# Relative scores of a mixture-of-experts attention: one matmul per query position in four column groups, in place of one wide product per query tile

## The chip, the cores and the metric

The kernel runs on one core of one Trainium2 chip. The metric is the device time of one execution in microseconds (us), lower is better.

## The reference, cut to what matters

64 sequences of 81 tokens (49 image patches and 32 text tokens, 256 features) pass through a patch embedding, a causal attention with 16 heads, and a block with a mixture of attention experts and a mixture of feed-forward experts. The change lies in the mixture of attention experts, with 8 experts, 128 features per head and a table of 129 relative positions:

```python
q = (einsum('bsd,edh->bseh', x, q_w) + q_b) * HD ** -0.5
k = x @ k_w + k_b
scores = einsum('bqeh,bkh->beqk', q, k)                 # per sequence and expert 81 x 81
rel_s = einsum('bqeh,rh->beqr', q, rel_table)
rel_idx = clip(pos[None, :] - pos[:, None], -64, 64) + 64
scores = scores + take_along_axis(rel_s, rel_idx, axis=-1)
p = softmax(scores)
```

The feed-forward part after it (`_moe_ffn`) has 16 experts, 128 hidden features and two experts chosen per token.

## The kernel before, in words

The sequences are worked in 16 groups of four (`NB = 4`, `GT = 324` tokens). A loop body handles the attention and the expert attention of group g (and the first part of group g + 1), and beside it the feed-forward experts of group g - 1. That second stream is cut into 32 units, "up" and "down" of each of 16 experts, each six matmuls of 324 columns. `fill(n)` in an engine's program means: the next n units are done here. The order of everything on every engine, and where units are put in, is written out by hand; `SR_FILLS` gives the units inside the stage of the relative scores. All waits are on semaphores.

The stage that the change touches, in the order of TensorE's program:

- L725: the queries of expert e for all four sequences, 128x324, one bank each. ScalarE copies them to `qeT[128, sequence, expert*81 + position]` (L1013).
- `s2_scores(b)` (L741): per sequence the 648 rows (expert, position) are cut into six tiles of 108. A tile is the stationary operand, and `krel[:, b, :]` is the moving one: 81 keys of the sequence and, next to them, the relative table widened to 161 columns. So each tile gives 108 x 242, of which 161 are the relative scores, unshifted. Two tiles share a bank. ScalarE (L1021) copies two of three such banks to `sr`, VectorE (L1403) the third.
- SyncE's queue then stores the 161 relative columns of `sr` to DRAM (`rel_store`, L423, one DMA of 108 partitions x 6 x 644 B per sequence) and loads them back skewed, 81 of 161 per row, to `relb` (`rel_back`, L410, six DMAs per sequence, `PIECES`). Ahead of that it loads `moa_ow` into `turns` (L418), and in between it stores and reloads the gates (L430, L434).
- VectorE, for sequence 0, adds `relb` (L1440), takes the row maximum (L1441) and subtracts it (L1442). For sequences 1 to 3 GpSimd adds (L1152) and subtracts (L1157), VectorE takes the maximum (L1408). ScalarE takes the exponential (L1029), VectorE the sum (L1413) and scales by the gate over the sum (L1420 to L1422).
- TensorE meanwhile transposes the gates (`gates1_transposed`, L782; ScalarE copies them out, L1049), computes `patches(g + 1)` (L479, two chunks of 12 matmuls) into banks `pa[0]` and `pa[1]`, spreads the gates to rows (L802), and then waits in `p2_transposes(0)` (L752) for the first finished softmax. Per sequence follow transposes, a unit, the product with the values (L763), a unit, and later the output product with `moa_ow` (L771).

fp32 matmuls stand in the trace as two records each. L652 and L660 in the first attention (`y1_product`) are the one place where this kernel uses four column groups: weights of 32 columns go to `into[32 * j:32 * j + 32]` with j as the innermost loop.

Of the kernel before, what the change touches and what calls it, by code (L numbers as in the profile page):

```python
# [27 lines left out]
D = 256  # L28
# [16 lines left out]
KW = T + RW  # L45
# [6 lines left out]
FIRST_STEPS, BODY_STEPS = 2, 37  # L52
FILL_PROJ, FILL_LN = 2, 6
SR_FILLS = (0, 1, 1, 1)


PIECES = [(e, q, (e * T + q) // PT, (e * T + q) % PT, min(T - q, PT - (e * T + q) % PT))
          for e in range(EA // 2) for q in range(T) if q == 0 or (e * T + q) % PT == 0]
# [15 lines left out]
def build(nc, A, out):  # L74
    ctx = ExitStack()
    with ctx:
# [70 lines left out]
        krel = sb("krel", [128, NB, KW])  # L147
# [6 lines left out]
        sr_q8 = sb("sr", [128, NB, NP, KW])  # L154
        sr = sr_q8[0:PT]


        q8 = sr_q8[:].rearrange("p b e t -> p (b e t)")[:, 0:DC * HR * GT].rearrange("p (c b h) -> p c b h", c=DC, b=NB)

        normed1 = sr_q8[0:TT].rearrange("p b e t -> p (b e t)")[:, 0:NT * D].rearrange("p (n d) -> p n d", n=NT)  # L160
# [53 lines left out]
        rel_dram = nc.dram_tensor("rel_scratch", [NB, EA * T, RW], F32, kind="Internal")  # L214
# [23 lines left out]
        rel_out = [signal(f"rel_out{b}", 16) for b in range(NB)]  # L238
        relb_in = [signal(f"relb_in{b}", 16 * len(PIECES)) for b in range(NB)]
# [21 lines left out]
        sr_ps = signal("sr_ps", 3 * NB)  # L261
# [24 lines left out]
        sr_act = signal("sr_act", 2 * NB)  # L286
# [26 lines left out]
        sr_dve = signal("sr_dve", 2 * NB)  # L313
# [12 lines left out]
        s2_add = signal("s2_add", NB - 1)  # L326
# [22 lines left out]
        def _(sp):  # L349
# [27 lines left out]
            def body(g, do_b, do_next):  # L377
# [26 lines left out]
                def rel_back(b):  # L404

                    sp.wait_ge(rel_out[b].sem, rel_out[b].at(g, 16))
                    for e, q, tile, row, rows in PIECES:
                        skewed = bass.AP(tensor=rel_dram, offset=(b * EA * T + e * T + q) * RW + T - 1 - q,
                                         ap=[[RW - 1, rows], [EA // 2 * T * RW, 2], [1, T]])
                        sp.dma_start(relb[row:row + rows, b, tile:tile + NP // 2 + 1:NP // 2, :],  # L410
                                     skewed).then_inc(relb_in[b].sem, 16)

# [4 lines left out]
                sp.wait_ge(qe_ps.sem, qe_ps.at(g, EA))  # L417
                sp.dma_start(turns[:, :], A["moa_ow"]).then_inc(moa_ow_in.sem, 16)  # L418
                def rel_store(b):

                    sp.wait_ge(sr_act.sem, sr_act.at(g, 2 * b + 2))
                    sp.wait_ge(sr_dve.sem, sr_dve.at(g, 2 * b + 2))
                    sp.dma_start(rel_dram.ap()[b].rearrange("(i p) r -> p i r", p=PT),  # L423
                                 sr[:, b, :, T:KW]).then_inc(rel_out[b].sem, 16)

                fill(SR_FILLS[0])
                rel_store(0)
                rel_store(1)
# [3 lines left out]
                rel_back(0)  # L432
# [3 lines left out]
                fill(SR_FILLS[1])  # L436
                rel_store(2)
                rel_back(1)
                fill(SR_FILLS[2])
                rel_store(3)  # L440
                rel_back(2)
                fill(SR_FILLS[3])
                rel_back(3)
# [13 lines left out]
            for b in range(NB):  # L457
                sp.wait_ge(rel_out[b].sem, 16 * G)
# [4 lines left out]
        def _(pe):  # L463
# [67 lines left out]
            def body(g, do_b, do_next):  # L531
# [165 lines left out]
                if not do_b:  # L697
                    pe.wait_ge(w_late.sem, W_LATE)
                    pe.wait_ge(const_done.sem, 1 + NB)
# [27 lines left out]

                def s2_scores(b):

                    for j in range(3):  # L730
                        n = 3 * b + j
                        if n < 3:
                            pe.wait_ge(qe_act.sem, qe_act.at(g, EA - 2 + n))
                        elif n >= 4:
                            before, part = (n - 4) // 3, (n - 4) % 3
                            if part == 1:
                                pe.wait_ge(sr_dve.sem, sr_dve.at(g, 2 * before + 2))
                            else:
                                pe.wait_ge(sr_act.sem, sr_act.at(g, 2 * before + part // 2 + 1))
                        for i in range(2):  # L740
                            last = mm(pa[n % 4][0:PT, i * KW:(i + 1) * KW],  # L741
                                      qeT[:, b, (2 * j + i) * PT:(2 * j + i + 1) * PT], krel[:, b, :],
                                      start=True, stop=True)
                        last.then_inc(sr_ps.sem, 1)

                def p2_transposes(b):
                    pe.wait_ge(p2_dve.sem, p2_dve.at(g, b + 1))
                    for i in range(2):
                        if b == 0 and do_next:
                            pe.wait_ge(u_act.sem, u_act.at(g + 1, i + 1))  # L750
                        for j in range(NP // 2):
                            last = nc.tensor.transpose(pa[i][0:T, j * PT:(j + 1) * PT], sr[:, b, NP // 2 * i + j, 0:T],  # L752
                                                       ident[0:PT, 0:PT])
                        last.then_inc(p2T_ps.sem, 1)
# [30 lines left out]

                fill(SR_FILLS[0])
                s2_scores(0)
                fill(SR_FILLS[1])
                s2_scores(1)
                gates1_transposed()  # L790
                s2_scores(2)
                pe.wait_ge(g1T_act.sem, g1T_act.at(g, 1))
                fill(SR_FILLS[2])
                s2_scores(3)
                fill(SR_FILLS[3])

                if do_next:
                    pe.wait_ge(sr_act.sem, sr_act.at(g, 2 * NB - 1))
                    patches(g + 1, (0,))
                pe.wait_ge(sr_act.sem, sr_act.at(g, 2 * NB))  # L800
                pe.wait_ge(gates_in.sem, gates_in.at(g, 16))
                mm(pa[3][0:PT, 0:NB * NP], gate_rows[:, :], ident[0:NB * NP, 0:NB * NP],  # L802
                   start=True, stop=True).then_inc(gp_ps.sem, 1)
                if do_next:
                    patches(g + 1, (1,))
                pe.wait_ge(sr_dve.sem, sr_dve.at(g, 2 * NB))
# [75 lines left out]
        def _(act):  # L882
# [45 lines left out]
            def body(g, do_b, do_next):  # L928
# [74 lines left out]
                if not do_b:  # L1003
# [5 lines left out]
                A_(krel[:, :, 0:T], pa[1][:, 0:GT].rearrange("p (b t) -> p b t", b=NB), ACT.Identity,  # L1009
                   bias=moa_kb[:, 0:1]).then_inc(k2_act.sem, 1)  # L1010
                for e in range(EA):
# [3 lines left out]
                       bias=moa_qb[:, e:e + 1]).then_inc(qe_act.sem, 1)  # L1015

                def s2_out(b):

                    for j in (0, 2):
                        act.wait_ge(sr_ps.sem, sr_ps.at(g, 3 * b + j + 1))  # L1020
                        A_(sr[:, b, 2 * j:2 * j + 2, :], pa[(3 * b + j) % 4][0:PT, 0:2 * KW].rearrange("p (i k) -> p i k", i=2),  # L1021
                           ACT.Copy).then_inc(sr_act.sem, 1)

                def s2_soft(b):
# [4 lines left out]
                    A_(sr[:, b, :, 0:T], sr[:, b, :, 0:T], ACT.Exp).then_inc(s2_exp.sem, 1)  # L1029
# [12 lines left out]
                fill(SR_FILLS[0])  # L1042
                s2_out(0)
# [538 lines left out]
```

## Time and profile before

| | us |
|---|---|
| median of three runs | 1970.33 |
| lowest and highest | 1962.97 and 1973.93 |
| the profiled execution | 1973.15 |
| its span from first to last instruction | 1971.3 |
| TensorE busy | 1847.0 (94%) |
| VectorE, ScalarE, GpSimd busy | 1150.8 (58%), 783.4 (40%), 366.8 (19%) |

A busy time is the time in which at least one instruction of the engine runs. Matmuls are pipelined, so the mean duration of one is more than the distance from one to the next; the distance is read from start times. "Idle before" is time in which the engine stood still ahead of an instruction, and the name behind it is what ended that. DMA share is the mean busy share of the core's 16 DMA engines.

### The profile page before, as it was taken

The page shows a single profiled execution, that of the slowest core. Times are in us where ns is not written, and L with a number is a line of the kernel's source. Part 1 is how long each engine was busy: PE and PEld are TensorE (multiplying, and loading weights), DVE is VectorE, ACT ScalarE, POOL GpSimd, SP SyncE. Part 2 cuts the span into 40 slices and gives each one's busy share as a digit, 9 for nine tenths or more (in the row PEclk, how much of TensorE's full clock was granted, in tenths as well). Part 3 has the DMA queues.
Part 4 walks back from the last instruction along what each step waited for, and adds up shares of the span by engine and source line. Part 5 has one row for each costly group of instructions (what it writes and reads, how often), then busy time and mean ns, then how long its engine had stood idle before and what let it go on. Part 6 is the DMA issues. An engine that isn't in the chain of part 4 may idle for free.

```text
span 1971.3 us, 40610 instructions
## 1 busy us (share of the span) xinstructions
PE 1847.0 (94%) x15072; PEld 1527.9 (78%) x15072; DVE 1150.8 (58%) x3027; ACT 783.4 (40%) x1697; POOL 366.8 (19%) x342
## 2 busy tenths in 40 slices
PE   6689999999999999999999999999999999999987
PEld 5567878787787878778787887878778787787867
DVE  3637565574755647565574756557565574756544
ACT  2234443344433434443444434434443344434432
POOL 1112121121302112120211312113120211302110
PEclk8589999999999999999999999999999999999998
DMA  3322312233131232313223231222313123231222
GB/s 106 93 73 70 97 46 78 61 82 84 50 110 32 75 83 81 94 46 89 56 76 83 76 94 41 81 66 75 92 49 96 46 76 83 74 93 31 76 61 61
DMA packets 154126, 144.74 MB, mean 73 GB/s; under 512 B 70753, under 2 KB 141802, under 8 KB 149866
## 3 DMA queue, kind: packets, MB, share of 16 engines
q1 hardware_dynamic: 152042, 136.84, 26.1%
q10 hardware_dynamic: 1920, 5.31, 0.8%
q8 instruction: 152, 2.49, 0.5%
q14 instruction: 12, 0.10, 0.0%
HBM read 109.60 MB, written 32.51 MB: 72 GB/s over the span
## 4 chain that ended last, share of the span: by engine, by line
PE 66%; issue 16%; DVE 8%; POOL 3%; ACT 3%; DMA 2%; SPq 1%; POOLq 0%; DVEq 0%; ACTq 0%
PE pa L771 7%; PE pa L725 6%; PE pa L741 6%; PE pa L626 3%; PE p_acc L564 3%; PE pa L514 3%; PE p_up L550 3%; PE pa L763 3%; PE pa L639 3%; PE p_up L551 3%; PE p_up L552 3%; PE pa L526 2%; PE p_acc L566 2%; PE p_acc L567 2%; PE pa L479 2%
## 5 line engine op out<-in xcount | busy, mean ns | idle before, releaser
L1297 DVE SCALAR_TENSOR_TENSOR gated<-p_up,ff_b,gate 128x324 f32<-128x324 f32 x256 | 141.3, 552 | 229.3 <-PE p_up L552 223.1
L564 PE MATMUL p_acc<-hid_hi,w_hi 128*128 128x324 f32 x512 | 198.3, 387 | 12.0 <-DVE hid_lo L1265 11.1
L550 PE MATMUL p_up<-xn_hi,w_hi 128*128 128x324 f32 x512 | 186.5, 364 | 0.0
L937 ACT ACTIVATE hid_hi<-gated 128x324 fp32r<-128x324 f32 x256 | 120.5, 471 | 166.0 <-DVE gated L1297 93.8
L1142 POOL TENSOR_TENSOR scores_room<-scores_room,s2max 108x486 f32<-108x486 f32 x128 | 128.5, 1004 | 293.1 <-DVE s2max L1354 293.1
L771 PE MATMUL pa<-turns,ctxT 128*108 128x256 f32 x768 | 175.3, 382 | 1.7 <-ACT ctxT L1038 1.7
L741 PE MATMUL pa<-krel,qeT 128*108 128x242 f32 x768 | 168.3, 369 | 0.0
L1265 DVE SCALAR_TENSOR_TENSOR hid_lo<-gated,hid_hi 128x324 fp32r<-128x324 f32 x256 | 152.4, 595 | 17.6 <-ACT hid_hi L937 17.6
L1152 POOL TENSOR_TENSOR sr<-sr,scores_room 108x486 f32<-108x486 f32 x48 | 56.3, 1174 | 568.0 <-DMA scores_room<-rel_scratch 568.0
L551 PE MATMUL p_up<-xn_hi,w_lo 128*128 128x324 f32 x512 | 161.0, 314 | 0.0
L552 PE MATMUL p_up<-xn_lo,w_hi 128*128 128x324 f32 x512 | 160.0, 313 | 0.0
L566 PE MATMUL p_acc<-hid_hi,w_lo 128*128 128x324 f32 x512 | 159.5, 311 | 0.0
L567 PE MATMUL p_acc<-hid_lo,w_hi 128*128 128x324 f32 x512 | 159.2, 311 | 0.0
L771 PEld LDWEIGHTS pa<-turns,ctxT 128*108 128x108 f32 x768 | 130.8, 174 | 32.6 <-issue 3.1
L1126 POOL TENSOR_TENSOR rstd<-vareps,neg_half 108x3 f32<-108x3 f32 (+1 forms) x48 | 48.6, 1013 | 573.5 <-DVE vareps L1208 370.4
L741 PEld LDWEIGHTS pa<-krel,qeT 128*108 128x108 f32 x768 | 130.8, 173 | 25.2
L1403 DVE COPY sr<-pa 108x484 f32<-108x484 f32 x64 | 42.2, 659 | 172.3 <-PE pa L741 172.3
L725 PE MATMUL pa<-nT,turns 128*128 128x324 f32 x512 | 142.2, 436 | 0.0
L970 ACT ACTIVATE p1T<-pa 81x432 f32<-81x432 f32 x192 | 94.8, 524 | 88.6 <-PE pa L639 88.1
L564 PEld LDWEIGHTS p_acc<-hid_hi,w_hi 128*128 128x128 f32 x512 | 96.7, 189 | 41.1 <-issue 14.0
L725 PEld LDWEIGHTS pa<-nT,turns 128*128 128x128 f32 x512 | 96.0, 190 | 39.6
L1021 ACT ACTIVATE sr<-pa 108x484 f32<-108x484 f32 x128 | 73.5, 574 | 102.9 <-PE pa L741 102.8
(170 smaller groups left out, 3769.8 us busy)
## 6 DMA issues: line engine op xcount, KB each, us to landing
gate<-gate_scratch SPq DMA_DIRECT2D x224, 162.0 KB, 3.3
rel_scratch<-sr SPq DMA_DIRECT2D x64, 407.5 KB
turns<-moa_qw_in SPq DMA_DIRECT2D x16, 1024.0 KB, 6.6
turns<-moa_ow_in SPq DMA_DIRECT2D x16, 1024.0 KB, 4.8
xT<-x_in SPq DMA_DIRECT2D x16, 588.0 KB, 5.1
turns<-alibi_in SPq DMA_DIRECT2D x16, 410.1 KB
scores_room<-rel_scratch SPq DMA_DIRECT2D x128, 51.3 KB
out<-src ACTq DMA_DIRECT2D x16, 324.0 KB
```

Source lines behind the costliest of these rows:

```text
L550: mm(up, w1_hi[:, e, c, :], xn2_hi[:, c, :], start=(c == 0), stop=False)
L551: mm(up, w1_lo[:, e, c, :], xn2_hi[:, c, :], start=False, stop=False)
L552: last = mm(up, w1_hi[:, e, c, :], xn2_lo[:, c, :], start=False, stop=(c == DC - 1))
L564: mm(p_acc[m][:, 0:GT], w2_hi[:, e, cols], hid_hi[:, e % 2, :], start=(e == 0), stop=False)
L566: mm(p_acc[m][:, 0:GT], w2_lo[:, e, cols], hid_hi[:, e % 2, :], start=False, stop=False)
L567: last = mm(p_acc[m][:, 0:GT], w2_hi[:, e, cols], hid_lo[:, e % 2, :], start=False, stop=False)
L725: last = mm(pa[i][:, 0:GT], moa_qw[:, c, e, :], nT[:, c, :], start=(c == 0), stop=(c == DC - 1))
L741: last = mm(pa[n % 4][0:PT, i * KW:(i + 1) * KW], qeT[:, b, (2 * j + i) * PT:(2 * j + i + 1) * PT], krel[:, b, :], start=True, stop=True)
L771: mm(dst, ctxT[:, e, t * TT:(t + 1) * TT], moa_ow[:, e, :], start=(e == 0), stop=False)
L1142: nc.gpsimd.tensor_tensor(s1[:, b % 2, c], s1[:, b % 2, c], s1max[:, b % 2, c].unsqueeze(2).broadcast_to((PT, NP, T)), ALU.subtract).then_ ...
L1265: V.scalar_tensor_tensor(hid_lo[:, e % 2, :], gated[:, e % 2, :], 0.0, hid_hi[:, e % 2, :].bitcast(F32), ALU.max, ALU.subtract).then_inc(h ...
L1297: V.scalar_tensor_tensor(gated[:, e % 2, :], p_up[e % 2][:, 0:GT], ff_b1[:, e:e + 1], gate[:, e % RING, :], ALU.add, ALU.mult).then_inc(hi ...
```

## The change: what it does

The relative scores are no longer a part of the wide product. For each query position q there is one matmul: the stationary operand is the 32 columns (4 sequences x 8 experts) of `qeT` at that position, which lie 81 elements apart, and the moving operand is the 81 columns of the widened table that belong to q, so that the result is already shifted. Positions are dealt to four column groups of 21, 21, 21 and 18, and four banks take six, six, six and three positions of each group. ScalarE copies out banks 0 and 2, VectorE banks 1 and 3, to `rel_rows[32 * j + (sequence, expert), position * 81 + key]`. One DMA per bank stores it to DRAM in the order (sequence, expert, q, k), and once all four have landed, one DMA per sequence loads `relb` and `moa_ow` is loaded after them.

The key scores are matmuls of 81 columns, six per bank and sequence, and stay in PSUM; VectorE adds `relb` from there (`s2_add`) for all four sequences, and GpSimd no longer adds. The gates are transposed ahead of the stage and TensorE waits for their copy. The units in the stage are `(0, 3, 1)`: none, three after the key scores, one after the patches. `patches` chunk m waits for `s2_add(m)`, and the first transposes wait for all four `s2_add`.

```diff
-SR_FILLS = (0, 1, 1, 1)
+RJ = 4
+RQ = -(-T // RJ)
+PER_BANK = 512 // T
+SR_FILLS = (0, 3, 1)
+REL_BANKS = [(i, min(PER_BANK, RQ - i), len([j for j in range(RJ) if RQ * j + i < T])) for i in range(0, RQ, PER_BANK)]
...
-        rel_dram = nc.dram_tensor("rel_scratch", [NB, EA * T, RW], F32, kind="Internal")
+        rel_dram = nc.dram_tensor("rel_scratch", [NB, EA, T, T], F32, kind="Internal")
...
+                sp.wait_ge(g1T_act.sem, g1T_act.at(g, 1))
...
+                for n, (first, count, groups) in enumerate(REL_BANKS):
...
+                    sp.dma_start(bass.AP(tensor=rel_dram, offset=first * T, ap=[[RQ * T, groups], [T * T, 32], [1, count * T]]),
+                                 rel_rows[0:32 * groups, first * T:(first + count) * T]).then_inc(rel_out.sem, 16)
                 sp.wait_ge(gates_out.sem, gates_out.at(g, 16))
                 sp.dma_start(gate_rows[:, :], ...).then_inc(gates_in.sem, 16)
+                sp.wait_ge(rel_out.sem, rel_out.at(g, 16 * len(REL_BANKS)))
+                for b in range(NB):
+                    sp.dma_start(relb[:, b], rel_dram.ap()[b].rearrange("e q k -> (e q) k").rearrange(
+                        "(i p) k -> p i k", p=PT)).then_inc(relb_in[b].sem, 16)
+                sp.dma_start(turns[:, :], A["moa_ow"]).then_inc(moa_ow_in.sem, 16)
...
+                def rel_scores(n):
+                    first, count, groups = REL_BANKS[n]
+                    for i in range(count):
+                        for j in range(groups):
+                            q = RQ * j + first + i
+                            last = mm(pa[n][32 * j:32 * j + 32, i * T:(i + 1) * T],
+                                      qeT[:].rearrange("p b (e t) -> p (b e) t", t=T)[:, :, q],
+                                      rel_table[:, T - 1 - q:2 * T - 1 - q], start=True, stop=True)
+                    last.then_inc(rel_ps.sem, 1)
                 def s2_scores(b):
...
+                    for i in range(NP):
+                        last = mm(pa[b][0:PT, i * T:(i + 1) * T], qeT[:, b, i * PT:(i + 1) * PT],
+                                  k2T[:, b * T:(b + 1) * T], start=True, stop=True)
...
+                gates1_transposed()
+                pe.wait_ge(qe_act.sem, qe_act.at(g, EA))
+                pe.wait_ge(g1T_act.sem, g1T_act.at(g, 1))
                 fill(SR_FILLS[0])
+                for n in range(len(REL_BANKS)):
+                    rel_scores(n)
+                for b in range(NB):
+                    s2_scores(b)
                 fill(SR_FILLS[1])
+                pe.wait_ge(gates_in.sem, gates_in.at(g, 16))
+                mm(p_up[1][0:PT, 0:NB * NP], gate_rows[:, :], ident[0:NB * NP, 0:NB * NP], ...)
+                if do_next:
+                    for m in range(DC):
+                        pe.wait_ge(s2_sum.sem, s2_sum.at(g, m + 1))
+                        patches(g + 1, (m,))
+                pe.wait_ge(gp_dve.sem, gp_dve.at(g, 1))
                 fill(SR_FILLS[2])
+                pe.wait_ge(s2_sum.sem, s2_sum.at(g, NB))
...
+                def s2_add(b):
+                    dve.wait_ge(sr_ps.sem, sr_ps.at(g, b + 1))
+                    dve.wait_ge(relb_in[b].sem, relb_in[b].at(g, 16))
+                    V.tensor_tensor(sr[:, b], pa[b][0:PT, 0:NP * T].rearrange("p (i t) -> p i t", i=NP), relb[:, b],
+                                    ALU.add).then_inc(s2_sum.sem, 1)
...
+                fill(SR_FILLS[0])
+                rel_out_of(1)
+                rel_out_of(3)
                 fill(SR_FILLS[1])
+                s2_add(0)
+                s2_top(0)
+                dve.wait_ge(gp_ps.sem, gp_ps.at(g, 1))
+                V.tensor_copy(gate_pairs[:, :, :], p_up[1][0:PT, 0:NB * NP].rearrange("p (b i) -> p b i", b=NB)
+                              ).then_inc(gp_dve.sem, 1)
+                s2_add(1)
                 s2_total(0)
                 s2_factor(0)
                 s2_top(1)
+                s2_add(2)
+                s2_add(3)
```

ScalarE's program in the stage becomes: copy of the gates, `rel_out_of(0)`, `rel_out_of(2)`, three units, exponential of sequence 0, `hidden(g + 1)`, one unit; the small exponential of the gates moves ahead, between the query copies.

## Rows read from the trace of the kernel before

**Rows 1.** The page: busy time of the engines, and the chain that ended last.

```profile
PE 1847.0 (94%) x15072; PEld 1527.9 (78%) x15072; DVE 1150.8 (58%) x3027; ACT 783.4 (40%) x1697; POOL 366.8 (19%) x342
PE 66%; issue 16%; DVE 8%; POOL 3%; ACT 3%; DMA 2%; SPq 1%; POOLq 0%; DVEq 0%; ACTq 0%
```

**Rows 2.** Groups by form on PE: weights, moving form, count | busy, mean ns | idle.

```profile
L741 PE MATMUL pa<-krel,qeT 128*108 128x242 f32 x768 | 168.3, 369 | 0.0
...
L752 PE MATMUL pa<-ident,sr 108*81 108x108 f32 x384 | 52.2, 267 | 38.0 <-DVE sr L1422 31.7 <-ACT normed_room L890 5.8 <-issue 0.3
...
L660 PE MATMUL pa<-p1T,ones_pair 81*32 81x81 f32 x2048 | 50.4, 240 | 0.0
...
L857 PE MATMUL p_acc<-ff_gw,gated 128*108 128x16 f32 x192 | 20.7, 247 | 0.9 <-ACT gated L1086 0.9
```

**Rows 3.** The chain in order of time, 1040 to 1072 us: start, us, what.

```profile
1041.94 2.45 PE pa L741 x12
1044.39 0.14 PE p_acc L564
...
1045.29 2.45 PE pa L741 x12
1047.74 0.66 PE p_up L782 x8
1048.40 2.63 PE pa L741 x12
...
1055.25 1.99 PE pa L479 x12
```

**Rows 4.** Timeline of PE: start, us, line, out<-moving,weights, count, idle before.

```profile
998.07 0.77 PE L652 MATMUL pa<-p1T,ctxT 81*32 81x81 f32 x32
998.66 0.75 PE L660 MATMUL pa<-p1T,ones_pair 81*32 81x81 f32 x32
...
1041.78 2.61 PE L741 MATMUL pa<-krel,qeT 128*108 128x242 f32 x12
...
1059.88 0.50 PE L752 MATMUL pa<-ident,sr 108*81 108x108 f32 x3 [0.16 <-issue]
...
1065.40 0.78 PE L752 MATMUL pa<-ident,sr 108*81 108x108 f32 x6 [1.44 <-DVE sr L1422]
```

**Rows 5.** Timelines of ACT, DVE and SyncE's queue in the same stage.

```profile
1041.98 0.53 ACT L1013 ACTIVATE qeT<-pa,moa_qb 128x324 f32<-128x324 f32 x1 [0.56 <-PE pa L725]
...
1048.44 0.43 ACT L1049 ACTIVATE nT<-p_up 8x324 f32<-8x324 f32 x1
...
1056.22 0.61 ACT L1029 ACTIVATE sr<-sr 108x486 f32<-108x486 f32 x1 [0.40 <-DVE sr L1442]
...
1054.13 0.67 DVE L1440 TENSOR_TENSOR sr<-sr,scores_room 108x486 f32<-108x486 f32 x1 [1.06 <-DMA scores_room<-rel_scratch]
...
1048.38 0.33 SPq L423 DMA_DIRECT2D rel_scratch<-sr  x1
...
1051.43 0.71 SPq L410 DMA_DIRECT2D scores_room<-rel_scratch  x2
```

**Rows 6.** The page's DMA issues: KB each, us from issue to landing.

```profile
gate_scratch<-g_rows SPq DMA_DIRECT2D x16, 20.2 KB, 1.5
```

**Rows 7.** Windows: engines, then PEclk, DMA share and GB/s of each stretch.

```profile
1044.50:1045.50 1.00, 1.00 (x8) 0.97 (x7) 0.31 (x3) 0.73 (x3) 0.00 (x0) 1.00 1.01 418
1046.50:1047.50 1.00, 1.00 (x7) 0.72 (x5) 0.47 (x1) 0.22 (x1) 0.00 (x0) 1.00 0.81 237
...
1063.50:1064.50 1.00, 0.46 (x4) 0.18 (x2) 0.93 (x3) 0.48 (x2) 1.00 (x1) 1.00 0.40 79
...
1049.00:1050.00 1.00, 1.00 (x6) 0.84 (x5) 0.00 (x0) 0.57 (x1) 0.00 (x0) 1.00 0.58 157
```

**Rows 8.** PE's timeline in the last group, and the window behind that stall.

```profile
1884.95 0.75 PE L752 MATMUL pa<-ident,sr 108*81 108x108 f32 x6 [3.14 <-DVE sr L1422]
...
1885.70:1889.10 3.40, 3.40 (x12) 2.77 (x10) 2.07 (x4) 1.47 (x4) 1.49 (x2) 0.52 0.59 147
```

More of the change, by code:

```diff
@@ L237, in build @@
         txt_in = signal("txt_in", 16 * DC)
-        rel_out = [signal(f"rel_out{b}", 16) for b in range(NB)]
-        relb_in = [signal(f"relb_in{b}", 16 * len(PIECES)) for b in range(NB)]
+        rel_out = signal("rel_out", 16 * len(REL_BANKS))
+        relb_in = [signal(f"relb_in{b}", 16) for b in range(NB)]
         gates_out = signal("gates_out", 16)
@@ L403, in body @@
                         sp.dma_start(hT[:, c, :, NPATCH:T], A["txt"][g + 1, :, c]).then_inc(txt_in.sem, 16)
[L404 to L411, printed above, removed]
                 fill(2 + 2 * NB)
@@ L456, in _ @@
             sp.wait_ge(out_free.sem, 16 * (G + 1))
-            for b in range(NB):
-                sp.wait_ge(rel_out[b].sem, 16 * G)
+            sp.wait_ge(rel_out.sem, 16 * len(REL_BANKS) * G)
             sp.wait_ge(gates_out.sem, 16 * G)
@@ L726, in body @@
                     last.then_inc(qe_ps.sem, 1)
-                def s2_scores(b):
[L730 to L744, printed above, removed]
+                def rel_scores(n):
[7 more added lines that the diff above has]
+                    last.then_inc(rel_ps.sem, 1)
+                def s2_scores(b):
+                    if b % 2 == 0:
+                        pe.wait_ge(rel_act.sem, rel_act.at(g, b // 2 + 1))
+                    else:
+                        pe.wait_ge(rel_dve.sem, rel_dve.at(g, b // 2 + 1))
+                    for i in range(NP):
+                        last = mm(pa[b][0:PT, i * T:(i + 1) * T], qeT[:, b, i * PT:(i + 1) * PT],
+                                  k2T[:, b * T:(b + 1) * T], start=True, stop=True)
+                    last.then_inc(sr_ps.sem, 1)
                 def p2_transposes(b):
@@ L1015, in body, with rel_out_of @@
                        bias=moa_qb[:, e:e + 1]).then_inc(qe_act.sem, 1)
[L1017 to L1022, printed above, removed]
+                    if e == 1:
+                        act.wait_ge(less_dve.sem, less_dve.at(g, 1))
+                        A_(gexp[0:T, 0:NB * (EA + 1)], less[0:T, 0:NB * (EA + 1)], ACT.Exp).then_inc(gexp_act.sem, 1)
+                def rel_out_of(n):
+                    first, count, groups = REL_BANKS[n]
+                    act.wait_ge(rel_ps.sem, rel_ps.at(g, n + 1))
+                    A_(rel_rows[0:32 * groups, first * T:(first + count) * T], pa[n][0:32 * groups, 0:count * T],
+                       ACT.Copy).then_inc(rel_act.sem, 1)
                 def s2_soft(b):
@@ L1400, in body, with rel_out_of @@
                 dve.wait_ge(lg_dve.sem, lg_dve.at(g, 1))
[L1401 to L1408 removed]
+                def rel_out_of(n):
+                    first, count, groups = REL_BANKS[n]
+                    dve.wait_ge(rel_ps.sem, rel_ps.at(g, n + 1))
+                    V.tensor_copy(rel_rows[0:32 * groups, first * T:(first + count) * T],
+                                  pa[n][0:32 * groups, 0:count * T]).then_inc(rel_dve.sem, 1)
@@ new lines, in s2_add @@
+                def s2_add(b):
[3 more added lines that the diff above has]
+                                    ALU.add).then_inc(s2_sum.sem, 1)
+                def s2_top(b):
+                    dve.wait_ge(s2_sum.sem, s2_sum.at(g, b + 1))
+                    last = V.tensor_reduce(s2max[:, b, :], sr[:, b], AX.X, ALU.max)
+                    if b == 0:
+                        step(g, last)
+                        V.tensor_tensor(sr[:, 0], sr[:, 0], s2max[:, 0].unsqueeze(2).broadcast_to((PT, NP, T)),
+                                        ALU.subtract).then_inc(s2_first.sem, 1)
+                    else:
+                        last.then_inc(s2_max.sem, 1)
```

137 lines of the change are left out of this document (41 added, 96 removed).

## The prediction, made before the changed kernel was run

> **What bounds the kernel now.** The page first: TensorE (PE) is busy 94% of the span and carries 66% of the chain that ended last, with 16% "issue" and no other engine above 8% [rows 1]. So a saving counts if it shortens PE's work or a wait in which PE stands. Next the groups by form: the wide product L741 is 768 records, and PE never idled before one; the transposes L752, which wait for the softmax, had 31.7 us of waiting for L1422 in 16 groups, 2 us each [rows 2]. Last one group of sequences in order of time. I set zero at 1041.8, where the queries' matmuls end and L741 begins [rows 4]. L741 comes in four portions of 12 records, 2.45, 2.45, 2.63 and 2.45 us, 10.0 in all; the third follows the gates' 0.66; a unit of the other stream takes 0.90 (1044.39 to 1045.29); a patches chunk takes 2.0 to 2.2 [rows 3]. Sequence 0's add (L1440) starts at 12.3, on arrival of relb, and the first transposes (L752) at 18.1; the next ones come 5.5 later, after a stall of 1.44 [rows 4, 5]. In these 18.1 us PE hardly stands: the round trip through DRAM hides under L741 and three units.
>
> **The change, part by part.** I compute when the first transposes come, which by then have one more unit (0.90) behind them.
>
> *Gates first.* ScalarE's last query copy runs from 0.2 to 0.7 [rows 5]. PE does the gates' transposes (0.66, moved, not new), then waits for their copy; L782 at 1047.74 to the end of L1049 at 1048.87 was 1.15 [rows 3, 5]. PE starts the relative matmuls at 1.25, 0.6 of that idle and new.
>
> *Relative matmuls.* 81 of them, 162 records. The nearest rows are those of the first attention: 32 records of 32-column weights and 81 moving columns in four column groups take 0.59 us, 18 ns each; L660 is 50.4/2048 = 25 ns [rows 2, 4]. If the groups did not overlap, L782 prices one at 0.66/8 = 82 ns [rows 3]. I take 20, the form being the same: 3.3 us (bounds 3.0 and 13.3). Done at 4.6; banks at 2.25, 3.25, 4.25, 4.6.
>
> *Key matmuls.* 48 records with 108-column weights, 81 moving. L857, with the same weights and 16 moving, is 20.7/192 = 108 ns with its tail; L782, with 81 moving and few weights, 82 [rows 2, 3]. I take 90: 4.3 us (3.9 to 5.2), done at 8.9. Three units: 11.7. On PE alone the change is a gain: 10.0 us become 7.6 plus 0.6 idle.
>
> *Copies.* Some 0.6 us each, like L1029 and L1440 [rows 5]; banks 0 to 3 are out at 3.0, 4.0, 5.0, 5.3. No key matmul waits for them.
>
> *Stores.* Here the forecast is decided. How many DMA engines does one transfer use? A load of 128 partitions held the DMA share at 1.01 with 418 GB/s, a store of 108 rows x 6 pieces at 0.81 with 237 GB/s, the skewed pieces of 27 to 81 rows at 0.40 [rows 7]. Full, about 12/16, and at most 9/16: these are the largest numbers up to 16 that divide 128, 108 and 27, 54, 81. In the 108-row store the DRAM side was written as 108 outer, 6 inner, so the outermost written count decides. The new store has 4 (last bank 3) outermost on the DRAM side, against 128 (96) partitions; the common divisor is 4 (3). I take 4 engines, and 12 to 16 as the other end. Beside this stands the Trainium skill, "DMA: Bandwidth & Descriptors", "Why a DMA increments its semaphore by 16 and not by 1": each side's slowest dimension counts, and the transfer takes the largest number up to 16 that divides both. It is a rule against this change, and the trace's 0.81 and 1.01 agree.
>
> One engine moved 237/12 = 20 GB/s in 644 B pieces and 418/16 = 26 in 8 KB pieces [rows 7]. For 1944 B I take 22. A full bank is 32 rows per engine, 62 KB, 2.8 us; the last is 31 KB, 1.5. All queue on the same engines: 3 x 2.8 + 1.5 = 10.0 us (bounds 8.4 and 11). The first is issued at 3.0; from issue to landing a small store takes 1.5 [rows 6], and 1048.38 to the busy window from 1049 shows about 1 us before data moves [rows 5, 7]. All landed at 3.0 + 1.5 + 10.0 = 14.5. SyncE waits for that; behind this wait in its queue stand the relb loads, moa_ow (moved there from the stage's start) and the gate loads of the units, none of which is needed before relb is. The gates' rows, stored and loaded in the same queue, arrive late too; PE's wait for them begins at 11.7 and ends near 14.7, inside the longer one.
>
> *Loads of relb.* Before, six pieces per sequence took SyncE 2.85 to 7 us to issue; now one DMA. The last pieces of sequence 0 were issued from 1051.43 in 0.71, so the last at about 1051.8, and L1440 began at 1054.13, 2.3 later [rows 5]. One whole transfer has 54 rows per engine instead of 18, some 0.8 more: 3.2. relb(0) lands at 17.7, the others 1.3 apart, then moa_ow, 8 us before its use.
>
> *Behind the add.* VectorE is free from 12.1 (up to then its part of the three units). s2_add(0) 17.8 to 18.4, and only then may PE compute patches(0). VectorE continues: maximum, subtract, gates' copy, s2_add(1) to 20.6, sum 21.4, factors 22.5, maximum(1) 23.2, s2_add(2), s2_add(3) to 24.5, each pass 0.66 [rows 5]. PE: patches 18.5 to 22.8, a unit 23.7, then it waits for the last add: first transposes at 24.5, less the unit 23.6. Before 18.1: **5.5 us later**. PE stands 6.4 us from 12 to 18.4 and 0.8 at the end.
>
> *Given back.* GpSimd's adds before the second transposes vanish, but ScalarE's copy of the unit now comes ahead of the second exponential; I get the second transposes 4.75 after the first instead of 5.5: -0.8.
>
> *Clock.* A stall of 3.14 us in the last group was followed by 3.4 us at a granted clock of 0.52, the 1.2 GHz level [rows 8]. A 6.4 us stall should bring that on in every group: 1.7 lost, of which 0.8 goes into the wait for the last add. +1.0 (0 to 3).
>
> **Sum.** 14 middle groups x (5.5 - 0.8 + 1.0) = 80; the first has no units to hide behind and stalls already (+6.5 - 0.8 + 0), the last has no patches (+6.7, +1): 13.4. Together +94 on the profiled 1973.15, whose span is 1971.3; the median lies 3 below it: 1970 + 94 = 2064, **2065 us**.
>
> **The rivals.**
>
> *A, stores are spread over 12 to 16 engines.* For it: the SBUF side has 128 partitions, and nothing in the trace shows a four-engine transfer. Against it: the shares above. Then a bank takes 0.9 us, all stores have landed at 8.0, relb(0) at 11.1, under VectorE's units; s2_add(0) starts at 12.1, PE waits 0.75 before patches and 0.5 before the transposes, which come at 18.75 - 0.9 = 17.85, and -0.8 behind. About -1 x 14, and nearly nothing in the first and last groups: 1956. Decision point: stores landed before 9.0 leave relb hidden; each us beyond costs one per group, 16 in all. Where PE's saving counts fully (2.4 - 0.6 more per group) 1930 is the floor.
>
> *B, the weight loads are slow.* The 32 columns lie 324 B apart; every row of the trace has contiguous ones. At twice the price (2 x 26 ns) the matmuls take 8.6 us. With spread stores relb(0) lands at 15.7, PE gets through its units at 17 and the transposes come at 24.1: +4.3 per group, 2040. On top of narrow stores it delays the last store by 1.3: 2085. The Trainium skill, "SBUF — State Buffer", its note on cachelines, gives 16 B lines and a penalty for each access that crosses one, so fp32 at a step over four elements pays; it is about such weights, and no row here shows it.
>
> *C, the change does not do what it says, the column groups do not overlap:* 13.3 us of matmuls, relb(0) past 21: about 2120.
>
> **How the numbers follow.** A run can tell 0.5%, about 10 us. Narrow stores 0.54 (2065; own range 2030 to 2100), A 0.26, of it 0.20 faster by over 0.5% and 0.06 within, B alone 0.10, B with narrow stores 0.07, C 0.03. So faster 0.20, same 0.06, slower 0.74. The range 1948 to 2100 takes in most of A and leaves out C and the far ends.
>
> **What would show it.** The DMA share while the stores run: near 0.25 (narrow) or 0.75 and more (A). The time from the first store's issue to s2_add(0): 14.8 or 8 to 9. PE's idle time before L802's and L479's successors: 6 us and more per group, released by relb loads, with PEclk 5 in slices behind it. Relative matmuls: distance 20 ns, or 50 and more (B, C). VectorE's time from the first to the fourth add: 6.7. The prediction is wrong if PE's busy time falls and no wait takes its place, or if it stands in the relative matmuls themselves.

## The result, and the profile after

| | us |
|---|---|
| the changed kernel, median of four runs | 2154.57 (2149.81 to 2159.67) |
| the kernel before, four runs beside it | 1967.90 (1962.97 to 1973.93) |
| ratio, 95% interval | 1.094 [1.0917, 1.0963] |
| the profiled execution, its span | 2149.81, 2148.0 |

Slower by 187 us. The forecast was 2065, in a range that ended at 2100: the direction was right, the size was half of what came. TensorE's mean granted clock was 0.930 of full speed (before 0.977). The page's busy times and chain:

```profile
PE 1894.8 (88%) x17664; PEld 1590.2 (74%) x17664; DVE 1140.6 (53%) x3034; ACT 725.3 (34%) x1601; POOL 305.5 (14%) x294
...
PE 66%; DMA 10%; issue 10%; DVE 6%; ACT 5%; POOL 2%; SPq 1%; DVEq 0%; POOLq 0%; ACTq 0%
PE pa L763 8%; DMA rel_scratch<-sr 7%; PE pa L713 6%; PE pa L614 4%; PE pa L627 3%; PE pa L502 3%; PE p_acc L552 3%; PE p_up L538 3%; PE pa L514 3%; PE p_up L539 3%; PE p_up L540 2%; DMA scores_room<-rel_scratch 2%; PE pa L722 2%; PE pa L640 2%; PE p_acc L554 2%
```

PE was busy 94% of the span and is busy 88% [rows 1]; DMA went from 2% of the chain to 10%, and 7% is one name, the stores of the relative scores. PE's groups by form show where it stood (weights, moving form, count | busy, mean ns | idle before):

```profile
L467 PE MATMUL pa<-xT,tok_w 128*128 128x196 f32 x384 | 108.9, 468 | 53.6 <-DVE sr L1394 46.4 <-DMA xT<-x_in 7.2
L614 PE MATMUL pa<-qeT,sr 64*108 64x81 f32 x1536 | 107.3, 290 | 37.2 <-issue 30.9 <-ACT qeT L969 6.3
L722 PE MATMUL pa<-rel_table,qeT 128*32 128x81 f32 x2592 | 55.6, 235 | 21.6 <-issue 11.8 <-ACT nT L1037 9.8
L790 PE MATMUL p_up<-ident,ctxT 24*108 24x24 f32 x32 | 6.3, 275 | 51.8 <-DMA ctxT<-gate_scratch 51.8
```

The patches and the gates' rows in the kernel before, where neither had such a wait:

```profile
L479 PE MATMUL pa<-xT,tok_w 128*128 128x196 f32 x384 | 72.5, 340 | 7.3 <-DMA xT<-x_in 7.3
L802 PE MATMUL pa<-ident,ctxT 24*108 24x24 f32 x32 | 5.8, 257 | 0.5 <-DMA ctxT<-gate_scratch 0.5
```

Two kinds of idle time are new. 98 us (46.4 and 51.8) are waits for what comes out of DRAM: patches (L467) for the first addition (L1394), and the gates' rows (L790). The other is "issue", 43 us at L614 and L722, where PE waits for nothing that the profile shows (before, 6.6 us at L626); L614, the first attention's scores, is a part that the change doesn't touch. The timeline of one group's stage: PE (start, us, line, count, idle before). Zero is now 1004.31, where the queries' matmuls end:

```profile
1004.31 0.73 PE L774 MATMUL p_up<-ident,gates 81*8 81x81 f32 x8
1005.64 2.71 PE L722 MATMUL pa<-rel_table,qeT 128*32 128x81 f32 x138 [0.61 <-ACT nT L1037]
1008.96 0.78 PE L722 MATMUL pa<-rel_table,qeT 128*32 128x81 f32 x24 [0.60 <-issue]
1009.67 4.79 PE L734 MATMUL pa<-k2T,qeT 128*108 128x81 f32 x48
...
1020.37 0.36 PE L790 MATMUL p_up<-ident,ctxT 24*108 24x24 f32 x2 [3.19 <-DMA ctxT<-gate_scratch]
1023.88 6.86 PE L467 MATMUL pa<-xT,tok_w 128*128 128x196 f32 x24 [3.16 <-DVE sr L1394]
...
1031.47 0.72 PE L744 MATMUL pa<-ident,sr 108*81 108x108 f32 x6
```

VectorE's in the same stage:

```profile
1023.09 0.67 DVE L1394 TENSOR_TENSOR sr<-pa,scores_room 108x486 f32<-108x486 f32 x1 [5.65 <-DMA scores_room<-rel_scratch]
```

SyncE's queue:

```profile
1007.38 4.25 SPq L422 DMA_DIRECT2D rel_scratch<-sr  x4
1011.76 0.46 SPq L425 DMA_DIRECT2D ctxT<-gate_scratch  x1
1020.08 2.50 SPq L429 DMA_DIRECT2D scores_room<-rel_scratch  x4
```

The stage is the forecast one, somewhat later at each step. The stores are issued from +3.1, all have landed at +15.8 (SyncE goes on at 1020.08), the first addition starts at +18.8, and the first transposes (L744) come at +27.2; before it was +18.1 [rows 4]. The windows of that stretch: engines, then PEclk, DMA share, GB/s.

```profile
1012.00:1014.00 2.00, 2.00 (x23) 2.00 (x23) 0.00 (x0) 0.00 (x0) 0.00 (x0) 1.00 0.28 100
1014.00:1016.00 2.00, 2.00 (x17) 2.00 (x17) 0.00 (x0) 0.47 (x1) 0.00 (x0) 1.00 0.27 94
1018.00:1020.00 2.00, 0.00 (x0) 0.00 (x0) 0.00 (x0) 0.00 (x0) 0.00 (x0) 1.00 0.15 43
1022.00:1024.00 2.00, 0.12 (x1) 0.12 (x1) 0.88 (x2) 0.00 (x0) 0.00 (x0) 0.60 0.89 219
1024.00:1026.00 2.00, 2.00 (x7) 2.00 (x7) 1.95 (x5) 0.61 (x1) 0.00 (x0) 0.50 1.11 303
1026.00:1028.00 2.00, 2.00 (x8) 2.00 (x8) 1.90 (x5) 0.00 (x0) 0.00 (x0) 0.50 0.97 397
1028.00:1030.00 2.00, 2.00 (x10) 2.00 (x9) 1.58 (x4) 0.74 (x2) 1.00 (x1) 0.69 0.35 130
```

While the stores run the share is 0.27, some four engines of 16, at 94 to 100 GB/s. Behind the stall the clock is at 0.50 (1.2 GHz), and the patches take 6.86 us. Lastly PE's timeline at the start of the loop body, where L614 follows the branch:

```profile
1075.70 0.60 PE L614 MATMUL pa<-qeT,sr 64*108 64x81 f32 x6
1078.68 1.08 PE L614 MATMUL pa<-qeT,sr 64*108 64x81 f32 x18 [2.38 <-issue]
...
1080.41 2.46 PE L614 MATMUL pa<-qeT,sr 64*108 64x81 f32 x24
```

Windows there:

```profile
1077.00:1078.00 1.00, 0.00 (x0) 0.00 (x0) 0.00 (x0) 0.00 (x0) 0.00 (x0) 1.00 0.00 0
1081.00:1082.00 1.00, 1.00 (x16) 1.00 (x16) 0.96 (x3) 0.40 (x1) 0.85 (x1) 0.50 0.07 18
```

PE stands 2.38 us, released by no engine and no data, and behind that the clock is at 0.50 again. The pause comes in 13 loop bodies, 2.1 to 2.7 us each, always behind the sixth record of L614. One thing moves with it: at the start of each of the 13 (within 0.3 us) there is a single packet of 16 KB of the queue whose kind the profile calls "instruction", and PE goes on 2.3 to 2.9 us after it.

### The profile page after: what moved, and what is told of

Same layout as the page of the kernel before. It is cut to its first block, busy times and chain, and to the rows that moved or that the text cites. A ratio compares the mean times of both kernels' runs of the same rounds, so it can differ in the third digit from the quotient of the medians.

```text
span 2148.0 us, 45192 instructions
## 1 busy us (share of the span) xinstructions
PE 1894.8 (88%) x17664; PEld 1590.2 (74%) x17664; DVE 1140.6 (53%) x3034; ACT 725.3 (34%) x1601; POOL 305.5 (14%) x294
## 4 chain that ended last, share of the span: by engine, by line
PE 66%; DMA 10%; issue 10%; DVE 6%; ACT 5%; POOL 2%; SPq 1%; DVEq 0%; POOLq 0%; ACTq 0%
PE pa L763 8%; DMA rel_scratch<-sr 7%; PE pa L713 6%; PE pa L614 4%; PE pa L627 3%; PE pa L502 3%; PE p_acc L552 3%; PE p_up L538 3%; PE pa L514 3%; PE p_up L539 3%; PE p_up L540 2%; DMA scores_room<-rel_scratch 2%; PE pa L722 2%; PE pa L640 2%; PE p_acc L554 2%
## 5 line engine op out<-in xcount | busy, mean ns | idle before, releaser
L538 PE MATMUL p_up<-xn_hi,w_hi 128*128 128x324 f32 x512 | 200.1, 391 | 4.6 <-DVE gate_pairs L1433 4.6
L552 PE MATMUL p_acc<-hid_hi,w_hi 128*128 128x324 f32 x512 | 190.2, 371 | 9.5 <-DVE hid_lo L1248 9.5
L539 PE MATMUL p_up<-xn_hi,w_lo 128*128 128x324 f32 x512 | 168.4, 329 | 0.0
L540 PE MATMUL p_up<-xn_lo,w_hi 128*128 128x324 f32 x512 | 166.4, 325 | 0.0
L1141 POOL TENSOR_TENSOR sr<-sr,s2max 108x486 f32<-108x486 f32 x48 | 47.9, 998 | 832.5 <-DVE s2max L1399 832.5
L467 PE MATMUL pa<-xT,tok_w 128*128 128x196 f32 x384 | 108.9, 468 | 53.6 <-DVE sr L1394 46.4
L467 PEld LDWEIGHTS pa<-xT,tok_w 128*128 128x128 f32 x384 | 104.2, 289 | 55.1 <-issue 52.1
L614 PE MATMUL pa<-qeT,sr 64*108 64x81 f32 x1536 | 107.3, 290 | 37.2 <-issue 30.9
L614 PEld LDWEIGHTS pa<-qeT,sr 64*108 64x108 f32 x1536 | 94.8, 199 | 54.5 <-issue 40.4
L552 PEld LDWEIGHTS p_acc<-hid_hi,w_hi 128*128 128x128 f32 x512 | 96.7, 189 | 32.2 <-DVE hid_lo L1248 13.4
```

The costliest lines, as they stand in the source:

```text
L467: last = mm(pa[m][:, 0:GP], tok_w1[:, c, m * 128:(m + 1) * 128], xT[:, c, :], start=(c == 0), stop=(c == PC - 1))
L538: mm(up, w1_hi[:, e, c, :], xn2_hi[:, c, :], start=(c == 0), stop=False)
L539: mm(up, w1_lo[:, e, c, :], xn2_hi[:, c, :], start=False, stop=False)
L540: last = mm(up, w1_hi[:, e, c, :], xn2_lo[:, c, :], start=False, stop=(c == DC - 1))
L552: mm(p_acc[m][:, 0:GT], w2_hi[:, e, cols], hid_hi[:, e % 2, :], start=(e == 0), stop=False)
L614: last = mm(pa[2 * (b % 2) + r][0:PT, n * T:(n + 1) * T], q8[half, c, b, i * PT:(i + 1) * PT], kT[half, c, b * T:(b + 1) * T], start=True, ...
```

## Experiments

Three suspects: the way of the scores through DRAM, the clock behind a stall, and that pause behind the branch. All kernels were timed against the kernel before on their own chip.

**The pause: the same instructions in another place.** 64 instructions that do nothing of use (16 small matmuls), once, ahead of the loop. They move all of PE's later code. "Pad" is what the text calls them.

```diff
             pe.wait_ge(w_first.sem, 32)
+            pe.wait_ge(x_in.sem, 16)
+            for _ in range(16):
+                mm(pa[0][:, 0:64], tok_w1[:, 0, 0:128], xT[:, 0, 0:64], start=True, stop=True)
             patches(0)
```

In the changed kernel:

> The changed kernel with 16 small matmuls (64 PE instructions) ahead of everything, nothing else. Theory I (instruction supply): the 2.4 us stall in the first score matmuls behind the loop's branch (12 instructions behind the branch, ended by a 16 KB instruction transfer) depends on where the code lies; shifted by 64 instructions it goes below 0.5 us in the 14 loop bodies and takes its half-clock stretch of 6.8 us with it: -4.6 us per body, 2150 becomes 2085 to 2095. Rival: the stall comes from what the change computes (more instructions in the body, a late semaphore); it stays and the time is 2150 to 2160.

The same lines in the kernel before:

> The kernel before with the same 16 matmuls ahead. Theory I: here the boundary lay 80 instructions behind the branch; shifted by 64 it comes to 16, as in the changed kernel, and the kernel before gets the 2.4 us stall and a half-clock stretch per loop body: 1968 becomes 2020 to 2040, although no line of the loop is changed. Rival (it belongs to the change): 1968 to 1975.

And 40 matmuls (160 instructions) in the kernel before, later in the study:

> The kernel before with 160 instructions on TensorE's queue ahead of the first patches, in place of the 64 that cost it 69 us. Theory (the pause behind the loop's branch depends on where the code lies, not on how much of it runs once ahead of the loop): the pause is gone again, issue ahead of the first score matmuls falls from 75 to under 25 us in all, and the time is 1965 to 1975 us. Rival (anything put ahead of the loop costs): 2035 us or more.

| | no pad | 64 instructions | 160 |
|---|---|---|---|
| before | 1968 to 1970 | 2038.3 (2028 to 2052), ratio 1.0334 [1.0285, 1.0384] | 1978.3, ratio 1.006 [1.0036, 1.0084] |
| after | 2154.6 | 2084.3, ratio 1.0583 [1.056, 1.0607] | |

The first attention's scores by form, in the changed kernel with 64:

```profile
L614 PE MATMUL pa<-qeT,sr 64*108 64x81 f32 x1536 | 89.6, 265 | 7.8 <-ACT qeT L972 6.4 <-issue 1.2
```

In the kernel before, without a pad:

```profile
L626 PE MATMUL pa<-qeT,sr 64*108 64x81 f32 x1536 | 96.4, 265 | 13.0 <-issue 6.6 <-ACT qeT L977 5.9
```

The same with 64:

```profile
L626 PE MATMUL pa<-qeT,sr 64*108 64x81 f32 x1536 | 113.7, 302 | 37.5 <-issue 31.7 <-ACT qeT L980 5.4
```

The same with 160:

```profile
L626 PE MATMUL pa<-qeT,sr 64*108 64x81 f32 x1536 | 89.6, 264 | 6.8 <-ACT qeT L980 6.4 <-issue 0.3
```

The pause goes from the one kernel and comes in the other, and goes again with 160: the place decides, not the amount. Even the spot in the program fits. In the kernel before without a pad PE shows a short wait (0.46 us in the body at 519) behind the 40th matmul record from the first of these scores on, which is 80 instructions; with 64 more ahead, the long pause comes behind the 9th, 18 instructions, in each of its 13 bodies, and again 2.2 to 2.8 us after a 16 KB packet. Where no pause follows, such a packet comes 0.3 to 0.5 us behind the scores' start all the same (seven bodies of the three kernels looked at).

As measured, taking the pause away changes the kernel after by -70.3 us, and bringing it on changes the one before by +69.2 (interval 56 to 76, since its four runs spread). In the changed kernel issue falls by 40 us (30.9 to 1.2 at L614, 11.8 to 1.9 at L722), and L614 itself by 18 (107.3 to 89.6); the wait for the gates' rows grows by 15 (51.8 to 66.7). Like against like, the change costs 115 us without the pause (2084.3 to 1969.1) and 116 with it (2154.6 to 2038.3).

The pads also cost time of their own, since they run before the first patches: the next matmuls behind the patches (L476, L488) start 5.6 us later in the changed kernel, 7.3 in the kernel before, and 16.5 with 160. This accounts for the 1978.3 of the last, which was expected at 1965 to 1975. An estimate with it taken off: the pause is worth 76 us in the changed kernel and 62 to 69 in the one before, and the change by itself costs 110 (2078.7 to 1969.1) to 117 (2078.7 to 1961.8, the kernel before with 160). So some 110 to 117 of the 187 us are the change's own, and 70 to 76 are where its code came to lie.

**The stores, cut so that each has 32 partitions as its outermost count** on both sides: one DMA per bank and column group, 15 in place of 4 (no pad).

```diff
-                    sp.dma_start(bass.AP(tensor=rel_dram, offset=first * T, ap=[[RQ * T, groups], [T * T, 32], [1, count * T]]),
-                                 rel_rows[0:32 * groups, first * T:(first + count) * T]).then_inc(rel_out.sem, 16)
+                    for j in range(groups):
+                        sp.dma_start(bass.AP(tensor=rel_dram, offset=(RQ * j + first) * T, ap=[[T * T, 32], [1, count * T]]),
+                                     rel_rows[32 * j:32 * j + 32, first * T:(first + count) * T]).then_inc(rel_out.sem, 16)
```

> The changed kernel with each bank's store cut into one DMA per column group, 32 partitions each, so that 32 and not 4 is outermost on both sides; 15 DMAs in place of 4, all data and waits the same. Narrow-store theory: the DMA share during the stores rises from 0.27 to 0.7 and more, the first add comes at 13 to 14 us behind the queries in place of 18.8, PE's stalls before patches fall from 6.3 us to 1 to 2 and patches run at full clock: -7 to -8.5 us per group, 2155 becomes 2020 to 2045. Rival (the store's time is that of writing DRAM, or SyncE's 15 issues at 0.3 us cost as much as is gained): 2110 or more.

Measured 2090.7, ratio 1.0614 [1.057, 1.0658]: 64 us less, and 46 above the upper end of what was expected. SyncE's queue in one stage (zero is 979.67):

```profile
982.75 8.16 SPq L424 DMA_DIRECT2D rel_scratch<-sr  x15
...
992.07 2.32 SPq L431 DMA_DIRECT2D scores_room<-rel_scratch  x4
```

The windows while it issues:

```profile
986.00:988.00 2.00, 2.00 (x24) 2.00 (x23) 0.00 (x0) 0.00 (x0) 0.00 (x0) 1.00 0.26 63
988.00:990.00 2.00, 2.00 (x24) 2.00 (x23) 0.00 (x0) 0.00 (x0) 0.00 (x0) 1.00 0.48 126
```

15 issues take SyncE 8.16 us, 0.54 each; the stores have landed at +12.4 in place of +15.8, and the first addition starts at +15.3. That the issuing is now what takes the time, the next run shows. The pause behind the branch was still there (31.4 us of issue).

**The stores on two queues.** The same, with the 64 instructions, and ScalarE's banks stored from ScalarE's own queue:

```diff
...
+                    act.wait_ge(rel_act.sem, rel_act.at(g, n // 2 + 1))
+                    for j in range(groups):
+                        act.dma_start(bass.AP(tensor=rel_dram, offset=(RQ * j + first) * T, ap=[[T * T, 32], [1, count * T]]),
+                                      rel_rows[32 * j:32 * j + 32, first * T:(first + count) * T]).then_inc(rel_out.sem, 16)
```

> The changed kernel with the 64 instructions ahead of the first patches, and each bank's store cut by column groups; the stores of ScalarE's banks are issued on ScalarE's own queue, those of VectorE's on SyncE's. Theory (once 16 engines can share the stores, the 15 issues of 0.54 us on one queue were what bound them, 8.2 us): in two halves the last store lands 3 to 4 us earlier, the scores are added 12 to 13 us behind the stage's start in place of 15.3, and the time is 1970 to 2000 us. Rival (each narrow store has a time of its own in the DMA engines, or ScalarE's evictions now come late): 2020 us or more.

Measured 1966.4, ratio 0.9988 [0.9976, 1.0]. That is 118 us less than the same kernel with four stores on one queue: all that the change cost by itself. A window while the stores run:

```profile
934.00:935.00 1.00, 1.00 (x13) 1.00 (x13) 0.00 (x0) 0.00 (x0) 0.00 (x0) 1.00 0.80 199
```

SyncE's queue, the loads of relb:

```profile
936.91 2.36 SPq L430 DMA_DIRECT2D scores_room<-rel_scratch  x4
```

VectorE, the first addition:

```profile
939.81 0.67 DVE L1402 TENSOR_TENSOR sr<-pa,scores_room 108x486 f32<-108x486 f32 x1 [0.47 <-DMA scores_room<-rel_scratch]
```

Zero is 927.09: landed at +9.8, first addition at +12.7, and the mean clock is 0.976, as before (0.977). The DMA share is 0.80 at 199 GB/s where it was 0.27 at 94.

**No wait for the round trip.** With the 64 instructions; the rows that are added come from another tensor, with no wait for the stores. The kernel leaves the relative scores out of the sum, and still stores them.

```diff
...
-                sp.wait_ge(rel_out.sem, rel_out.at(g, 16 * len(REL_BANKS)))
                 for b in range(NB):
-                    sp.dma_start(relb[:, b], rel_dram.ap()[b]...
+                    sp.dma_start(relb[:, b], A["alibi"][:, b % 2].rearrange("p (i t) -> p i t", i=NP)
```

> The changed kernel with the 64 instructions ahead of the first patches; the rows that are added to the scores are loaded from the table of position biases, with no wait for the relative scores' stores (these are still made and stored). The relative scores are therefore missing from the attention scores. Theory (the whole of the 115 us that the change costs by itself is the way through HBM): with no wait for it the time falls below the kernel before, to 1925 to 1960 us, since the stage has 1.8 us less of matmuls. Rival (part of the cost is in PSUM, that key scores hold four buffers until the addition, or in the evictions): above 1985 us still.

Measured 2061.3, ratio 1.0471 [1.0454, 1.0489]: 23 us less than with the wait (2084.3), and a miss of 100 us, the most telling one. By its number the rival (PSUM or the evictions) came true. But the kernel with two queues keeps the key scores in the same PSUM buffers until the addition, copies out the same banks, and is at 1966, so they are not what costs 100 us. Zero is 967.02; SyncE's queue, the loads:

```profile
975.39 2.33 SPq L428 DMA_DIRECT2D scores_room<-alibi_in  x4
```

VectorE, the first addition:

```profile
984.16 0.67 DVE L1396 TENSOR_TENSOR sr<-pa,scores_room 108x486 f32<-108x486 f32 x1 [4.94 <-DMA scores_room<-alibi_in]
```

The loads are issued at +8.4, and the addition starts 8.8 us later, at +17.1; in the changed kernel it was 3.0 us from issue to addition. In the changed kernel the stores' data ended at about +14.7 (the share falls in the window from 1018). The same point here is 981.7, and the addition is 2.4 us behind it. Two more rows: PE's wait for the gates' rows, a load of 10 KB issued behind the stores, and a window in which the loads' data already moves.

```profile
983.28 0.55 PE L789 MATMUL p_up<-ident,ctxT 24*108 24x24 f32 x2 [4.32 <-DMA ctxT<-gate_scratch]
980.00:982.00 2.00, 0.00 (x0) 0.00 (x0) 0.00 (x0) 0.00 (x0) 0.00 (x0) 1.00 1.03 365
```

So the engines take up the loads (the share rises from 0.28 to 1.03 while the stores' time runs out), but a load is complete, and the addition or the transpose can start, only after the narrow stores issued ahead of it in the same queue; the 10 KB issued by 975.3 are used at 983.28. It is not the wait that costs most, but the time in which four engines carry the stores. (That each engine works off its queue in order, so that the loads' share on those four comes last, fits this and is argued, not measured; the 1 MB load of moa_ow right behind the loads is there in both kernels.) With wide stores and the wait kept (1966) it goes 95 us better than with narrow stores and no wait.

**The clock.** 40 useless matmuls of 324 columns where PE stands ahead of the gates' rows:

```diff
                 fill(SR_FILLS[1])
+                if do_b:
+                    pe.wait_ge(hid_dve.sem, hid_dve.at(gb, ups))
+                    for _ in range(40):
+                        mm(p_up[0][:, 0:GT], w1_hi[:, 0, 0, :], xn2_hi[:, 0, :], start=True, stop=True)
                 pe.wait_ge(gates_in.sem, gates_in.at(g, 16))
```

> The changed kernel with 40 matmuls of 324 columns (6 us, their result is overwritten and used by nobody) in the stall before the gates' rows. They add PE work and take no wait away. Clock theory: the granted clock stays at 1.00 through patches, which run in 4.3 in place of 6.9 us; 2155 becomes 2110 to 2125 (2.2 to 2.6 us in each of 15 groups, a little more if the second half-clock stretch goes too). Rival (the clock costs nothing, since the adds are late anyway): 2150 to 2165.

Measured 2145.0, ratio 1.0896 [1.0872, 1.092]: less gain than expected, though the patches are at full speed again:

```profile
1012.70 6.39 PE L790 MATMUL p_up<-xn_hi,w_hi 128*128 128x324 f32 x40
1019.62 4.24 PE L467 MATMUL pa<-xT,tok_w 128*128 128x196 f32 x24 [0.24 <-DVE sr L1398]
```

6.86 us became 4.24, but the pause behind the branch was still there, and the first attention's scores behind it took 112.5 us in all for 107.3. So the same again with the 64 instructions:

> The changed kernel with both earlier edits together: 64 instructions ahead of the first patches (2084.3 us by themselves) and 40 useless matmuls where TensorE stands before it waits for the gates' rows. Theory (the clock is a cost of its own): with the pause behind the loop's branch gone, no second half-clock stretch can take the place of the first; the patches take 4.2 us in place of 5.7 to 6.9 and the clock stays at 1.00, so 2084 - 15 x 2 to 3 = 2040 to 2055 us. Rival (the time is set by the round trip alone, and what TensorE does meanwhile is nothing): 2080 to 2090 us.

Measured 2064.1, ratio 1.0481 [1.0463, 1.0498]: 20.2 us less than without the 40 (29 to 44 were expected), clock 0.976 in place of 0.946. That is the clock's share of the 115 us, 1.35 us in each of the 15 groups that compute patches. The other 95 us (90 to 97 with the pad taken off) are put down to the later stage, by subtraction.

**Can it win?** PE still stands 1.24 us before the patches and 0.43 before the first transposes in the two-queue kernel. A unit more ahead of them, `SR_FILLS = (0, 4, 1)`:

> The kernel with the stores on two queues (1966.4 us), with four units of the other stream ahead of the first wait for the relative scores in place of three, and still one behind it (SR_FILLS 0, 4, 1 in place of 0, 3, 1). In the kernel as it was, TensorE stands 1.24 us in each group before the patches and 0.43 before the first transposes. Theory (that wait is idle time that a unit of 0.90 us can fill, and the unit is not missed later): 13 to 17 us less, 1950 to 1955 us, under the kernel before. Rival (VectorE's part of the unit, 1 us, now comes ahead of the first addition, so that the wait moves with it): 1962 to 1972 us.

Measured 1984.6, ratio 1.0069 [1.0052, 1.0087]. And `(0, 4, 0)`:

> The same with the fourth unit taken from behind the patches (SR_FILLS 0, 4, 0). Theory: the 1.24 us before the patches fall to 0.3, but the wait before the transposes grows from 0.43 to 1.5 us, since the softmax sets it: no gain, 1962 to 1972 us. Rival (the first wait is the one that counts, and the second is hidden): 1955 us or less.

Measured 1987.4, ratio 1.0085 [1.0066, 1.0104]. Both are worse than (0, 3, 1), which neither theory gave, and it isn't the pause come back: issue ahead of the first attention's scores is 2.7 and 1.7 us in all. The mechanism of the first rival is there: the first addition comes 13.7 us behind the stage's start (12.7 with three units), since VectorE's part of the fourth unit comes ahead of it. With (0, 4, 1) the unit is also missed later, at the transposes of the normalized rows, which now wait for VectorE (the waits of PE; for L1204 the two-queue kernel has 5.3 us at L459 into pa):

```profile
PE pa L459 <- DVE sr L1204: 12.7, 16, 4.7
PE p_up L459 <- DVE normed_room L1204: 11.9, 16, 3.4
PE p_up L791 <- DVE gated L1288: 9.8, 15, 0.7
```

With (0, 4, 0) L791 waits the same 9.8 us, and the first transposes wait for ScalarE's copies of the patches, 1.39 us in the group at 955.30, where 1.5 were expected; with three units this wait is 0.6 us in all:

```profile
PE pa L745 <- ACT normed_room L886: 19.2, 15, 1.4
```

No version here beats the kernel before by more than can be told from no change. The 1966.4 of the two-queue kernel has the pad's own 6.8 us in it; taken off, an estimate, 1960 stand against 1962 for the kernel before at its best place (1978.3 less 16.5), so that at like places too the two are hardly apart.

## Why the prediction was right or wrong

*What bounds it, and narrow stores: right.* The share of 0.27 at 94 to 100 GB/s is 4 engines at 23.5 to 25 GB/s each (22 was taken), as the outermost count of 4 gave. The Trainium skill, "DMA: Bandwidth & Descriptors", "Why a DMA increments its semaphore by 16 and not by 1", has this rule: each side's slowest dimension counts, and the transfer takes the largest number up to 16 that divides both. Here trace and runs agree with it: 32 as the count on both sides gave a share of 0.80. The stores landed at +15.8 for 14.5, the gates' rows came at +16.1 for 14.7.

*Matmuls: right.* 138 relative records in 2.71 us are 19.6 ns each (20 taken), with weights at a step of 324 B; the key matmuls took 4.79 us (4.3 taken). Rival B is not seen, nor is rival C. The note on cachelines of the Trainium skill ("SBUF — State Buffer") stood beside B as if it were about weights; it doesn't speak of loading weights, and these weights show no such penalty: 19.6 ns against 18 for contiguous ones.

*Loads of relb and behind the add: right within 1 us.* 3.0 us from issue to addition (3.2 taken), addition at +18.8 (17.8), PE's two stalls ahead of it 6.35 us together (6.4), second transposes 4.6 us behind the first (4.75, by the rows at 1036.03 and 1031.47).

*Clock: right in kind, somewhat small.* +1.0 per group was taken from one stretch of 3.4 us [rows 8]; in this group windows of 0.50 to 0.69 cover 1022 to 1030, and the cost by experiment is 1.35. First transposes came at +27.2 for +24.5: 1.0 of the 2.7 from the late addition, most of the rest from patches of 6.86 us for 4.3.

*Sum: this step failed.* The sum took the rest of the loop as unchanged. It had no term for PE's own instructions, though 162 matmul records per group were added to its program (15072 to 17664 in all) and the kernel before already showed 6.6 us of "issue" ahead of L626. What stood there in place of nothing was 70 us (76 with the pad's own time taken off), the pause and the half-speed stretch behind it, and the range, which ended at 2100, held nothing for a cost outside the stage. Its other terms were somewhat small: +94 (its parts, 80 and 13.4, make 93) for the change itself stands against 115 measured (110 to 117), of which 95 are the later stage (78 taken, the first and last group with it) and 20 the clock (15 taken). With the pause gone the changed kernel gives 2084, inside the range and inside the 2030 to 2100 of the likeliest case; that the pause fell on the changed kernel and not on the one before was chance: no row that it read tells where the code lies.

*Rival A.* Its addition at 12.1 and its time of 1956 can be compared with the two-queue kernel: 12.7 and 1966. Spread stores don't win, because most of PE's saving on matmuls (busy 1847 to 1822 us) comes back as idle time (124 to 142 us of the span), above all 18.5 us before the patches and 9.8 for the gates' copy.

## What to carry to other kernels

Look at the outermost count of both sides of a DMA before merging stores: four DMAs of 128 partitions were slower here than 15 of 32, and here they also held up the later loads of their queue, waited for or not. When a kernel's time moves, compare "issue" ahead of the first instructions behind the loop's branch, and time a version whose code is only moved: here that alone was some 70 us, over 3%. Compare two versions at like places before judging the change between them, and take off what the added code costs by running.

## What the runs showed of the hardware that was not expected

- PE paused 1.9 to 2.7 us behind a branch, in the middle of a row of ready matmuls, depending on 64 instructions far ahead of it. That the engine waits for its instructions is argued: the pause follows the code's place and nothing else that was changed, its spot moves by the instructions added, and PE goes on 2.2 to 2.9 us after a 16 KB packet of the instruction queue in all 26 pauses. The expectation said that this packet ended the pause; it moves at its start. What sets good and bad places was not found; three offsets are too few.
- Filling the stall with useless matmuls, to keep the clock up, gained 10 us with the pause still there (2154.6 to 2145.0) and 20 us without it (2084.3 to 2064.1). In the first case 5 us of the gain were lost at the scores behind the pause (107.3 to 112.5 us); the rest was not traced.
- Issuing 15 small DMAs took SyncE 0.54 us each, enough to be the limit: shared with ScalarE's queue, the stores landed at +9.8 in place of +12.4.
